# Moving one fp32 split from ScalarE and GpSimd to VectorE in a fused graph-convolution and feed-forward kernel

### What does this kernel compute?

```python
edge_index = jnp.stack([src, dst])
x = x + gnn(layernorm(x), edge_index, W, b)      # x: 10000 x 1024 f32, W: 1024 x 1024
x = x + ffn(layernorm(x), U1, V1, b1, U2, V2, b2)
# gnn: h = x @ W; out = segment_sum(h[src] * norm[:, None], dst) + b; relu(out)
# ffn: (gelu((x @ U1) @ V1 + b1) @ U2) @ V2 + b2, with rank 256 and hidden width 64
```

### Which lines change?

ScalarE no longer copies the transposed tile to SBUF, and it signals `xT_ready` after its high part. VectorE, as the last thing of its step, subtracts that high part from `ps_t` and writes the low part; GpSimd's subtraction is gone. `turn_y`, which overwrites `ps_t`, now waits for the low part and not for ScalarE's copy.

```diff
@@ block.gpsimd
-            def low_transposed(m, j):
-
-                t = number(m, j)
-                pool.wait_ge(xT_ready, t + 1)
-                pool.tensor_tensor(xt_r[:, :, 1, :], xt_t.rearrange("p (k n) -> p k n", k=KC),
-                                   xt_r[:, :, 0, :].bitcast(F32), ALU.subtract).then_inc(xT_lo, 1)
...
-                    tm, tj = tile(m, j, -1)
-                    if exists(tm, tj):
-                        low_transposed(tm, tj)
@@ block.scalar
-                act.copy(xt_r[:, :, 0, :], ps_t[:, :].rearrange("p (k n) -> p k n", k=KC))
-                act.copy(xt_t, ps_t[:, :]).then_inc(xT_ready, 1)
+                act.copy(xt_r[:, :, 0, :], ps_t[:, :].rearrange("p (k n) -> p k n", k=KC)).then_inc(xT_ready, 1)
@@ block.vector
+            def low_transposed(m, j):
+
+                t = number(m, j)
+                dve.wait_ge(xT_ready, t + 1)
+                dve.tensor_tensor(xt_r[:, :, 1, :], ps_t[:, :].rearrange("p (k n) -> p k n", k=KC),
+                                  xt_r[:, :, 0, :].bitcast(F32), ALU.subtract).then_inc(xT_lo, 1)
...
-                    for shift, what in ((-2, hidden_low), (2, neighbour_rows), (1, low_part), (-2, result), (0, add_bias)):
+                    for shift, what in ((-2, hidden_low), (2, neighbour_rows), (1, low_part), (-2, result), (0, add_bias), (-1, low_transposed)):
@@ block.tensor, turn_y
-                wait(pe, xT_ready, t - 2)
+                wait(pe, xT_lo, t - 2)
```

### Where does the old version spend its time?

One profiled execution on the slowest core, in us unless ns is written; L12 is line 12 of the kernel. 1 busy time (PEld: TensorE's weight loads), 2 busy tenths in 40 slices (PEclk: granted clock), 3 DMA queues, 4 the chain that ended last, 5 costly groups with the idle time before them and its releaser, 6 DMA issues. The chain is left out here.

```text
span 1385.5 us, 22485 instructions
## 1 busy us (share of the span) xinstructions
PE 1283.3 (93%) x6707; PEld 1076.2 (78%) x6707; DVE 1138.8 (82%) x2815; ACT 726.7 (52%) x960; POOL 852.5 (62%) x625
## 2 busy tenths in 40 slices
PE   4083899999999999999999999999999999999995
PEld 3062688888888888888888888888888888888884
DVE  8997778888888888888888888888888888888863
ACT  2701365555555555655555555555555555555542
POOL 8895466656665666566556655665666566656542
PEclk9555799999999999999999999999999999999996
DMA  5011122222222212222222232222222222222100
GB/s 189 6 56 42 41 76 78 94 73 91 73 101 76 93 75 98 74 91 75 99 76 88 77 103 74 90 78 96 75 93 74 101 78 90 80 96 85 57 31 32
DMA packets 39996, 110.01 MB, mean 79 GB/s; under 512 B 12462, under 2 KB 13550, under 8 KB 39960
## 3 DMA queue, kind: packets, MB, share of 16 engines
q1 hardware_dynamic: 26056, 89.03, 17.7%
q0 software_dynamic: 13904, 20.55, 4.9%
HBM read 89.47 MB, written 41.00 MB: 94 GB/s over the span
## 5 line engine op out<-in xcount | busy, mean ns | idle before, releaser
L1038 PE MATMUL ps_z<-w_lo,yt_hi 128*128 128x512 f32 x1264 | 510.0, 403 | 0.0
L1038 PE MATMUL ps_z<-w_hi,yt_hi 128*128 128x512 f32 x1264 | 503.1, 398 | 0.8 <-DVE yt_lo L852 0.7
L1038 PE MATMUL ps_z<-w_hi,yt_lo 128*128 128x512 f32 x1264 | 496.1, 393 | 0.0
L387 POOL TENSOR_TENSOR gn_r<-shared,in_tile 128x1024 fp32r<-128x1024 f32 x79 | 190.8, 2415 | 349.2 <-issue 274.6
L1038 PEld LDWEIGHTS ps_z<-w_hi,yt_hi 128*128 128x128 f32 x1264 | 237.8, 188 | 54.8 <-DVE yt_lo L852 1.4
L1038 PEld LDWEIGHTS ps_z<-w_hi,yt_lo 128*128 128x128 f32 x1264 | 238.5, 189 | 46.1
L1038 PEld LDWEIGHTS ps_z<-w_lo,yt_hi 128*128 128x128 f32 x1264 | 238.6, 189 | 41.9
L394 POOL TENSOR_TENSOR xt_r<-shared,xt_r 128x1024 fp32r<-128x1024 f32 x79 | 191.4, 2423 | 111.6 <-ACT shared L555 111.6
L831 DVE TENSOR_TENSOR shared<-ps_z,shared 128x512 f32<-128x512 f32 x158 | 109.3, 692 | 131.8 <-PE ps_z L1038 131.8
L402 POOL TENSOR_TENSOR shared<-shared 128x1024 f32<-128x1024 f32 x79 | 190.6, 2413 | 5.5 <-ACT shared L540 5.5
L546 ACT ACTIVATE shared<-shared,f_bi,f_sc 128x1024 f32<-128x1024 f32 x79 | 98.3, 1245 | 117.1 <-DVE f_bi L792 117.1
(11 more groups left out here) (156 smaller groups left out, 2047.6 us busy)
## 6 DMA issues: line engine op xcount, KB each, us to landing
shared<-in_x SPq DMA_DIRECT2D x78, 512.0 KB, 3.3
out<-shared SPq DMA_DIRECT2D x78, 512.0 KB, 2.6
shared<-in_L_gnn_W SPq DMA_DIRECT2D x8, 512.0 KB, 3.3
shared<-in_x,idx_src POOLq DMA_INDIRECT x79, 4.3
g_dinv<-dinv_dram,idx_dinv POOLq DMA_INDIRECT x79, 3.1
shared<-in_L_ffn_U SPq DMA_DIRECT2D x1, 1024.0 KB, 5.7
shared<-in_L_ffn_V SPq DMA_DIRECT2D x1, 1024.0 KB, 7.3
shared<-in_L_gnn_b SPq DMA_DIRECT2D x1, 512.0 KB, 6.7
```

The source lines that it names most:

```text
L387: pool.tensor_tensor(gn_r[:, :], gn_t, gn_hi_t.bitcast(F32), ALU.subtract).then_inc(gn_lo, 1)
L1038: mm = pe.matmul(ps_z[:, h * H2:(h + 1) * H2], y_part, w_part, start=(k == 0 and part == 0), stop=last)
```

### How fast was the old version?

| what | before |
|---|---|
| time, median of 3 | 1387.94 us |
| span of the profiled execution | 1385.5 us |
| its TensorE matmul (PE) | 1283.3 us busy, 93% |
| its VectorE (DVE) | 1138.8 us busy, 82% |
| its GpSimd (POOL) | 852.5 us busy, 62% |
| its ScalarE (ACT) | 726.7 us busy, 52% |
| PE in the stretch from 400 to 1300 us | 100.00% busy, granted clock 1.00 |
| one step there, first `add_bias` half to the next (973.77 to 989.13 us) | 15.36 us |
| GpSimd's subtraction for `xT_lo` (L394) | 2423 ns each, x79 |
| ScalarE's copy that feeds it (L555) | 1.02 us at 712.98 us |

### Faster or slower?

About level: a run takes 0.46% more time than it did.

The changed kernel takes 1393.34 us (median of 5 executions, 1392.01 to 1395.19) against 1387.36 us for the kernel before (5 executions): a ratio of 1.0046, with a 95% interval of 1.0034 to 1.0059. It is slower by about 6 us, where 50 were forecast. The profiled execution has a span of 1391.5 us.

The account below looks back on a forecast made before the run. The prediction took TensorE, 100% busy in the steady loop, as the bound. Its waits for VectorE add 52 us over some 75 full steps, the drain returns about 2: 1388 + 50 = 1438 us, range 1420 to 1449.

Parts of the forecast that it names:

- the other side: Steady loop: VectorE's 0.95 us delay fits the slack, TensorE stays full, kernel takes 1385 us; faster by over 0.2%: chance 0.04.
- ScalarE's and GpSimd's work is off the path: Steady loop: taking 1.02 us from ScalarE and 2.42 us from GpSimd each step can't shorten a step.
- the 1.6 us of idle time before `add_bias`: VectorE, 0.81 us before each half: idle time lies before the new operation, so it can't absorb the delay.
- VectorE's two short waits: After `mix`: two waits of about 0.2 us absorb some 0.2 us net of hand-over; `low_part` about 0.95 us later.
- TensorE then stands 0.5 us before `ffn_out`: TensorE in each step: waits about 0.5 us there and 0.2 us more before `turn_x`, 0.7 us in all.
- The slack before `turn_x`: TensorE, from the end of `low_part` to the weight load: 0.31 us, of which 0.05 estimated for the signal.
- what TensorE loses isn't won back: VectorE's next `add_bias` waits for the late step's last matmul: a loop of about 16.05 us in place of 15.36.
- the shorter hand-over at the last tile: At the drain, after the steady loop: returns about 2 us.

### Why the prediction missed

Forecast were 1438 us, in a range of 1420 to 1449, and slower with a chance of 0.90. Slower is right; the time measured is 1393.3 us (1.0046 of before), and the loss of 6 us is an eighth of the forecast.

**The cause of the outcome.** VectorE gets an operation that costs 1.13 us of its time at the end of its step, and what it does next comes later. Its subtraction that makes the low half of the transposed neighbour rows (`low_part`) comes 0.49 us later on average. TensorE can begin the transposes of the normalised tile (`turn_x`) only when that is done, since both use one PSUM tile, and it now loses 0.10 us in each step at these transposes. The loop from TensorE's last matmul over VectorE and those transposes back to the last matmul grows from 15.367 to 15.495 us, in all 9.4 us; a shorter hand-over at the last tile returns 2.1 us. With the two pieces of TensorE that take VectorE's results moved one matmul (0.23 us) later, and every operation of the change kept, the step was 15.368 us and the kernel took 1384.6 us, against 1387.9 us for the kernel before beside it. With ScalarE's copy and GpSimd's subtraction taken out and nothing put in their place it took 1382.7 us, with the new operation added and both of them kept 1394.8 us. So what the forecast named as the other side, a delay that fits into the slack and a kernel of 1385 us, is what one matmul of room brought.

**Right: ScalarE's and GpSimd's work is off the path.** With both pieces kept beside the new operation, the step was 15.496 us, and 15.495 without them.

**Right: the 1.6 us of idle time before `add_bias` doesn't help.** The added work falls behind it, and the delay runs from VectorE's first operation of the next step (`mix`) on, which started 1.12 us later in the steps compared. The idle time did shrink by 0.37 us a step (from 98.4 to 76.0 us over 61 steps), but it lies behind `low_part` and brought that no earlier.

**Wrong, and most of the miss: that VectorE's two short waits absorb some 0.2 us of the added 1.14, so that `low_part` comes about 0.95 us later.** They absorbed 0.63 us in the step that was read (0.60 on average), and `low_part` came 0.48 us later (0.49 on average). I took one wait of 0.22 us and another of 0.23, and deducted a hand-over. But a record's length is not what an operation costs its engine. The second pair of statistics in front of the first wait is written with 1.27 us, and the same operation in the kernel after, behind which nothing waits, is followed 1.19 us after its start (706.16 to 707.35 us); so a gap of 0.22 us between the records is 0.30 us that can be used. In the same way the sum of the hidden parts is written with 0.29 us and is followed after 0.19 (707.35 to 707.54), and the gap of 0.23 us behind it is 0.33. I had used this very rule for the new operation (1.22 us long, 1.14 felt) and not for the waits. The Trainium skill, "VectorE: DVE Perf Modes", section "The DRAIN you can't avoid", says that a next operation which isn't held starts before the pipeline of the one in front is empty; the trace before agrees: a record that starts at 976.93 us and is 1.28 us long is followed by one that starts at 978.12, 0.09 us before its end. And nothing had to be deducted: in the kernel after, ScalarE's copy ended 0.83 us and GpSimd's sum 1.15 us before VectorE asked for them, so no hand-over was left to pay.

**Wrong, the rest of the miss: that TensorE then stands 0.5 us before `ffn_out` (the last product of the feed-forward layer, which takes `hidden_low` from VectorE) and 0.2 us more before `turn_x`, 0.7 in all.** The slack before `turn_x`, 0.26 us up to its weight load, was read nearly rightly; over the loop it is 0.21 us. By that the load comes 0.49 - 0.21 = 0.28 us late. But a late weight load isn't a late matmul. Before, the load ran 0.23 us ahead of its matmul, under the matmul in front; after, it runs 0.02 us ahead, and the way from the load to the next `add_bias` half shrank from 3.14 to 2.98 us. So 0.15 of the 0.28 us didn't show, and 0.13 was left. The forecast counted the load as if TensorE did nothing else meanwhile, and it did so before `ffn_out` too: there, where it wanted most of the wait, the load came late and used up most of its lead, but the first matmul started in its usual time, and the four together lost 0.02 us. From the forecast's 0.69 us (0.95 - 0.26) one comes to the measured 0.13 by 0.46 us for the short waits, 0.15 for the lead of the load, and 0.05 the other way for the slack.

**Right in kind, though the change hardly reached it: what TensorE loses isn't won back, a loop in which every further microsecond shows.** With the subtraction done twice the step grew by another 1.130 us to 16.625 and the kernel took 1480.7 us. The first 1.13 us cost 0.13, the second 1.13. If the cost is nothing up to some point and full beyond it, the point lies at 1.00 us of added work a step, and the forecast, with 0.7 us of loss, had put it about 0.57 us too early.

**Right: the shorter hand-over at the last tile returns about 2 us.** It was 2.1 us, 6.34 us down to 4.26 from the tile's transposes to `ffn_in`.

### What carries over to other kernels?

Here one engine was full and another fed it in a loop, and the price of added work had a knee: 0.13 us a step for the first 1.13 us, while there was slack, then the full 1.13 for the next. Other loops of this kind may well have one too. Before trusting such a sum, add up the slack from starts and not from the gaps between records, on both engines: the short waits behind the new work (0.45 us of gaps were 0.63 us here) and the lead of a weight load over its matmul (0.23 us here). If the result lies near the knee, look first for the order in which the full engine asks: one matmul later took back the whole loss in the loop.

### What did the runs show that I had not expected?

TensorE's "busy" share stays at 100.00% in windows of 100 us even where its step has grown by 0.8%. A matmul of the product is written with 0.39 us, and the next starts 0.23 us after it; where a transpose starts 0.29 us after it, the records still overlap, and no idle time is seen:

```profile
600.00:700.00 100.00, 100.00 (x517) 82.94 (x517) 89.07 (x235) 50.69 (x66) 44.27 (x38) 1.00 0.24 84
```

This is the window view of the kernel after (stretch, its length, then busy us of PE, PEld, DVE, ACT and POOL, granted clock, DMA share, GB/s). TensorE's busy share says 100.00, the granted clock says 1.00, and yet 0.13 us in each step are lost. What tells it is the number of matmuls, here 517 where the kernel before has 520: over the nine such windows from 400 to 1300 us there are 4700 in the kernel before and 4660 after, 0.85% fewer. The waits of the weight loads tell it too (19.2 us before `turn_x` over 61 steps), while the matmuls have none in this view.
